# The stage behind attention with features on partitions, and attention's outputs divided by their row sums where they are made

**Trace summary.** One profiled execution on the slowest core, in us unless ns is written; L12 is line 12 of the kernel. 1 busy time (PEld: TensorE's weight loads), 2 busy tenths in 40 slices (PEclk: granted clock), 3 DMA queues, 4 the chain that ended last, 5 costly groups with the idle time before them and its releaser, 6 DMA issues. The chain is left out here.

```text
span 2433.8 us, 29903 instructions
## 1 busy us (share of the span) xinstructions
PE 2224.4 (91%) x11092; PEld 1139.3 (47%) x11092; DVE 1332.9 (55%) x2334; ACT 1107.8 (46%) x2245; POOL 1291.4 (53%) x472
## 2 busy tenths in 40 slices
PE   7997789999999999999999999887788877899998
PEld 3454444454444444454444544333544443354555
DVE  4222557777777777777676766421766665122232
ACT  0223235566666666666565656643144545211111
POOL 2000126778888888989888898975033335200000
PEclk9998689999999999999999999987678887899998
DMA  7551311110100000000000000001000300344320
GB/s 303 215 206 56 89 43 38 43 28 24 31 19 19 19 19 12 14 7 11 18 11 18 10 18 4 5 1 41 35 18 18 151 0 1 128 147 157 144 65 7
DMA packets 42170, 133.44 MB, mean 55 GB/s; under 512 B 7976, under 2 KB 21448, under 8 KB 34824
## 3 DMA queue, kind: packets, MB, share of 16 engines
q1 hardware_dynamic: 41656, 131.19, 15.8%
q10 hardware_dynamic: 384, 0.52, 0.1%
HBM read 102.26 MB, written 8.98 MB: 46 GB/s over the span
## 5 line engine op out<-in xcount | busy, mean ns | idle before, releaser
L717 DVE TENSOR_REDUCE a_tops<-ap_slot 128x1 f32<-128x512 f32 (+3 forms) x1428 | 894.5, 676 | 428.4 <-PE ap_slot L779 310.8
L655 ACT ACTIVATE a_probs<-ap_score 128x512 f32<-128x512 f32 x1404 | 773.4, 597 | 591.1 <-PE ap_score L799 554.4
L616 POOL TENSOR_TENSOR a_pair_sum<-a_pair_sum,a_probs 128x2048 f32<-128x2048 f32 (+1 forms) x168 | 663.5, 3950 | 29.1 <-ACT a_probs L655 5.9
L799 PE MATMUL ap_score<-a_qst,kst 98*128 98x512 f32 x1404 | 628.6, 455 | 7.6 <-DMA a_qst<-shift_scratch 6.5
L779 PE MATMUL ap_slot<-kst,a_qst 96*128 96x512 f32 (+3 forms) x1568 | 592.0, 403 | 25.1 <-DMA a_qst<-a_q_low 23.9
L611 POOL TENSOR_TENSOR a_pair_sum<-a_probs 128x2048 f32<-128x2048 f32 (+3 forms) x136 | 451.0, 3316 | 215.4 <-ACT a_probs L655 214.6
L799 PEld LDWEIGHTS ap_score<-a_qst,kst 98*128 98x128 f32 x1404 | 269.0, 194 | 361.2 <-issue 317.4
L813 PE MATMUL ap_o<-a_probs,nb 128*32 128x512 f32 (+3 forms) x3520 | 403.3, 531 | 6.7 <-ACT a_probs L655 5.4
L779 PEld LDWEIGHTS ap_slot<-kst,a_qst 96*128 96x128 f32 x1568 | 303.1, 197 | 89.7 <-DVE a_tops L717 29.1
L953 POOL TENSOR_TENSOR p_zprod<-p_zprod 128x1024 f32<-128x1024 f32 (+2 forms) x78 | 121.9, 1563 | 272.5 <-ACT p_zprod L977 268.4
L1574 PE MATMUL mp_near<-moe_adj,z 128*128 128x512 f32 (+1 forms) x364 | 170.0, 585 | 7.7 <-DVE m_rep L1416 7.7
(11 more groups left out here) (192 smaller groups left out, 1688.6 us busy)
## 6 DMA issues: line engine op xcount, KB each, us to landing
g_adj<-adj_main SPq DMA_DIRECT2D x12, 1792.0 KB, 6.8
moe_adj<-adj_main SPq DMA_DIRECT2D x12, 1792.0 KB, 6.8
g_adj<-adj_main SPq DMA_DIRECT2D x12, 1536.0 KB, 6.2
moe_adj<-adj_main SPq DMA_DIRECT2D x12, 1536.0 KB, 6.3
a_qst<-a_q_high SPq DMA_DIRECT2D x184, 64.0 KB, 2.0
a_qst<-a_q_low SPq DMA_DIRECT2D x96, 64.0 KB, 2.0
o_scratch<-a_o_tile SPq DMA_DIRECT2D x24, 256.0 KB, 2.7
p_o_in<-o_scratch SPq DMA_DIRECT2D x6, 1024.0 KB, 4.8
```

The lines of the kernel that those rows point to most:

```text
L616: pool.tensor_tensor(to[:, :, c0:width], to[:, :, c0:width], probs[t % PROBS][:, :, c0:width], ALU.add)\
L655: act.activation(probs[t % PROBS][:, :, j * P:(j + 1) * P], ps_score[k % 3][:].rearrange("p (e s) -> p e s", e=NE), ACT.Exp).then_inc(prob ...
L717: dve.tensor_reduce(to, at, X, ALU.max).then_inc(slot_free, 1)
L799: last = pe.matmul(to, kst[0:ROWS, n, key_tile * P:(key_tile + 1) * P], qst[u % QBUFS][0:ROWS, :, j * P:(j + 1) * P], start=True, stop=Tru ...
```

**Timings so far.**

| what | before |
|---|---|
| time, median of 3 runs | 2449.53 us (2443.78 to 2452.33) |
| time of the profiled execution | 2435.63 us |
| span of its profile | 2433.8 us |
| PE (TensorE matmuls) busy | 2224.4 us, 91% |
| DVE (VectorE) busy | 1332.9 us, 55% |
| ACT (ScalarE) busy | 1107.8 us, 46% |
| POOL (GpSimd) busy | 1291.4 us, 53% |
| stretch of the post stage in the trace | about 1682 to 2094 us, first z work at 1775, last full step to 1990 |

**Task.**

```python
x = x + gnn0(layernorm(x), adj)
sx = x_hat @ hl_w + hl_b                         # 4 heads of 32 features
qkv = softmax(scores) @ v                        # 4 experts a head, causal
qkv = where(sx == 0, 0, qkv)
gs = softmax(concat_e(qkv) @ gate_w + gate_b)    # 4 gates a head
hn = layernorm(sum_e(qkv * gs) + sx) * ln_g + ln_b        # over 32 features
f = relu(mask(hn @ fc1 + fc1_b)) @ fc2 + fc2_b            # mask: hn == 0 gives 0
fout = layernorm(mask(f) + hn) * fnorm_g + fnorm_b        # over 32 features
x = x + fout * softmax(fout @ fgate)                      # one gate a head
node = layernorm(x) @ W1                                  # 16 factors a row
z = sum_k node[:, k] * (layernorm(x) @ W2[k])             # 16 products of 128x128
x = x + relu(adj @ z + node @ b)
x = x + moe(layernorm(x))
```

**Patch.** Attention divides by its row sums itself: VectorE inverts the copied sums in place and multiplies the outputs by them before they are stored, and TensorE turns no sums. In the post stage the features of all four heads lie on partitions: norms over 32 features are products with a centring matrix and a mean matrix, with Square, Ln and Exp on ScalarE (one table set); biases and gains are columns applied on the way out of a product. GpSimd masks the attention outputs, spreads the gates' shares and adds the halves of the weighed outputs. Of the 16 products of z, ScalarE scales eight and VectorE folds the other eight onto them. The row norm uses the statistics instructions of VectorE. The loops are unrolled, the attention outputs have two buffers, the load of the next stage's weights and adjacency is issued in the first step, and the bias of the second graph layer is a product with the node factors in the last stage.

```diff
--- before
+++ after
+    ("ident", P, P), ("gate_w", P, NE * NH * NE), ("gate_b", P, NH * NE), ("centre", P, P), ("mean", P, P),
+    ("fc1", P, D), ("fc2", P, D), ("ln_g", P, 1), ("ln_b", P, 1), ("fnorm_g", P, 1), ("fnorm_b", P, 1),
+    ("fc1_b", P, 1), ("fc2_b", P, 1), ("head_eps", P, 1), ("row_eps", P, 1), ("fgateT", P, NH),
+    ("node_w", P, NODE_K), ("node_w2", P, NODE_K * D),
...
-            extra += [("sums", v) for v in range(u) if t == self.last(v) + self.LAG + 2]
...
-                held(o_copied, u + 1)
+                held(o_shared, u + 1)
                 sp.dma_start(o_scratch[b, :, n, 0:nt * P], o_tile[u % 2][:, 0:nt * P]).then_inc(o_stored[u % 2], 16)
...
-            def invert_sums(u, s):
-                b, nt, n = units[u]
-                held(slot_ready, s + 1)
-                at = ps_slot[s % SLOTS][:, 0:nt * P].rearrange("p (t e r) -> p t e r", e=NE, r=HD)[:, :, :, 0]
...
+            def invert_sums(u, part):
+                quarter = slice(part * P, (part + 1) * P)
+                held(l_copied, u + 1)
+                if part < units[u][1]:
+                    dve.reciprocal(l_tile[:, quarter], l_tile[:, quarter]).then_inc(l_inverted, 1)
+            def share_outputs(u):
+                width = units[u][1] * P
+                held(o_copied, u + 1)
+                held(l_inverted, sum(nt for _, nt, _ in units[:u + 1]))
+                dve.tensor_tensor(o_tile[u % 2][:, 0:width], o_tile[u % 2][:, 0:width], l_tile[:, 0:width], ALU.mult)\
+                    .then_inc(o_shared, 1)
...
+            for t, (parts, extra) in enumerate(plan.steps):
+                done = [v for v in range(tiles[t][0]) if t == plan.last(v) + LAG + 2]
+                for i, part in enumerate(parts):
+                    for g in part:
+                        maxima(g, plan.at["max", g])
+                    for v in done:
+                        invert_sums(v, i)
+                for v in done:
+                    share_outputs(v)
...
-            def turn_sums(u):
-                to = slot_at("sums", u)
-                held(l_copied, u + 1)
-                for j in range(units[u][1]):
-                    last = pe.transpose(to[:, j * P:(j + 1) * P], l_tile[:, j * P:(j + 1) * P], w["ident"])
...
+        def steps():
+            size = lambda b: (b, QT if b < NB else LT) if 0 <= b <= NB else None
+            for s in range(NB + 3):
+                yield size(s), size(s - 1), size(s - 2), size(s + 1)
...
+            def load(b, nt):
+                if b > 1:
+                    held(weighed_ready, QT * (b - 1))
+                for n in range(NH):
+                    sp.dma_start(o_in[b % 2][n * HD:(n + 1) * HD, :, 0:nt * P],
+                                 o_scratch[b, :, n, 0:nt * P].rearrange("(e d) s -> d e s", d=HD)).then_inc(o_landed[b % 2], 16)
...
+                if mix and mix[0] == 0:
+                    prefetch(sp)
...
+            def mask(b, nt):
+                on, cols = o_in[b % 2], slice(0, nt * P)
+                held(o_landed[b % 2], 16 * NH * (b // 2 + 1))
+                if b > 0:
+                    held(masked, b)
+                pool.tensor_scalar(kept[:, cols], sxT[:, b * BLK:b * BLK + nt * P], 0.0, 0.0, ALU.is_equal, ALU.is_equal)\
+                    .then_inc(kept_ready, 1)
+                pool.wait_ge(kept_ready, b + 1)
+                pool.tensor_tensor(on[:, :, cols], on[:, :, cols], kept[:, cols].unsqueeze(1).to_broadcast([P, NE, nt * P]),
+                                   ALU.mult).then_inc(masked, 1)
+            def share(b, j):
+                heads = slice(j * NH, (j + 1) * NH)
+                shape = [P, NE, NH, HD]
+                held(gate_ready, b + 1)
+                if QT * b + j > 1:
+                    held(gate_spread, QT * b + j - 1)
+                pool.tensor_tensor(shares[j % 2][:], gate[:, heads, :].rearrange("p n e -> p e n").unsqueeze(3).to_broadcast(shape),
+                                   gsum[:, heads].unsqueeze(1).unsqueeze(3).to_broadcast(shape), ALU.mult).then_inc(shares_ready, 1)
...
+            def add_half(b, j):
+                cols = slice(j * P, (j + 2) * P)
+                held(weighed_ready, QT * b + j + 2)
+                pool.tensor_tensor(weighed[:, 0:2, cols], weighed[:, 0:2, cols], weighed[:, 2:4, cols], ALU.add)\
+                    .then_inc(halves_added, 1)
...
+            def sum_z(b, j):
+                link = Links(pool, z_links, 2 * (QT * b + j))
+                terms = zprod[j % 2]
+                held(z_folded, 2 * (QT * b + j + 1))
+                width = NODE_K * D // 4
+                while width > D:
+                    link(pool.tensor_tensor(terms[:, 0:width], terms[:, 0:width], terms[:, width:2 * width], ALU.add))
+                    width //= 2
+                pool.tensor_tensor(z[:, b * QT + j, :], terms[:, 0:D], terms[:, D:2 * D], ALU.add).then_inc(z_summed, 1)
...
+            mask(0, QT)
+            for mix, ffn, zsum, ahead in steps():
+                if ahead:
+                    mask(*ahead)
+                if mix:
+                    for j in range(mix[1]):
+                        share(mix[0], j)
+                    add_half(mix[0], 0)
+                if zsum:
+                    sum_z(zsum[0], 0)
+                if mix and mix[1] > 2:
+                    add_half(mix[0], 2)
+                if zsum:
+                    for j in range(1, min(zsum[1], 3)):
+                        sum_z(zsum[0], j)
+                if mix:
+                    not_zero(*mix)
...
+            def scales(b, nt):
+                width = nt * P
+                held(var_ready, b + 1)
+                if b > 0:
+                    held(normed_ready, b)
+                act.activation(scale[:, 0:width], ps_var[:, 0:width], ACT.Ln, bias=w["head_eps"]).then_inc(log_ready, 1)
+                held(log_ready, b + 1)
+                act.activation(scale[:, 0:width], scale[:, 0:width], ACT.Exp, scale=-0.5).then_inc(scale_ready, 1)
...
+            def scale_z(zsum, s):
+                if not zsum or s >= 4 * zsum[1]:
+                    return
+                b, _ = zsum
+                j, half = s // 4, s % 4 // 2
+                held(z_ready, 16 * b + s + 1)
+                held(node_ready, b + 1)
+                if half == 0 and QT * b + j > 1:
+                    held(z_summed, QT * b + j - 1)
+                for i in range(4):
+                    k = 4 * half + i
+                    last = act.activation(zprod[j % 2][:, k * D:(k + 1) * D], ps_z[0][:, i * D:(i + 1) * D],
+                                          ACT.Identity, scale=node[b % 2][:, j, k:k + 1])
+                last.then_inc(z_scaled, 1)
+            act.preload_act_table_set("natural_log_exp_and_others")
+            held(pack_landed, 16)
...
+            def weigh(b, j):
+                cols = slice(j * P, (j + 1) * P)
+                held(gate_spread, QT * b + j + 1)
+                if b > 0:
+                    held(centred, b)
+                dve.tensor_tensor(weighed[:, :, cols], ps_gate[:].rearrange("p (e s) -> p e s", e=NE), o_in[b % 2][:, :, cols],
+                                  ALU.mult).then_inc(weighed_ready, 1)
+            def norm_mix(b, nt):
+                width = nt * P
+                held(scale_ready, b + 1)
+                if b > 0:
+                    held(fx_ready, b)
+                dve.scalar_tensor_tensor(normed[:, 0:width], ps_cen[:, 0:width], w["ln_g"], scale[:, 0:width],
+                                         ALU.mult, ALU.mult).then_inc(normed_ready, 1)
...
+                for j in range(nt):
+                    last = dve.bn_stats(stats[:, j, :], xres[:, b * QT + j, :])
+                link(last)
+                for j in range(nt):
+                    last = dve.bn_aggr(moments[:, j, :], stats[:, j, :])
+                last.then_inc(moments_ready, 1)
...
+            def fold_z(zsum, s):
+                if not zsum or s >= 4 * zsum[1]:
+                    return
+                b, _ = zsum
+                j, half = s // 4, s % 4 // 2
+                held(z_ready, 16 * b + s + 1)
+                held(node_ready, b + 1)
+                held(z_scaled, 8 * b + 2 * j + half + 1)
+                for i in range(4):
+                    k = 4 * half + i
+                    terms = zprod[j % 2][:, k * D:(k + 1) * D]
+                    last = dve.scalar_tensor_tensor(terms, ps_z[1][:, i * D:(i + 1) * D], node[b % 2][:, j, 8 + k:9 + k], terms,
+                                                    ALU.mult, ALU.add)
+                last.then_inc(z_folded, 1)
...
+            def spread_gates(b, j):
+                held(shares_ready, QT * b + j + 1)
+                if QT * b + j > 0:
+                    held(weighed_ready, QT * b + j)
+                for e in range(NE):
+                    last = pe.transpose(ps_gate[:, e * P:(e + 1) * P], shares[j % 2][:, e, :, :].rearrange("p n d -> p (n d)"),
```

(173 more changed lines are left out.)

652 lines of the change are left out of this document (274 added, 378 removed).

**Forecast.** The prediction took handovers between engines, none of them full, to bound the post stage. Gains of 110 us there and 17 in attention, less 4 in the last stage, took 123 off 2449.5: about 2326 us, range 2265 to 2390.

**After the run.** The edit saved 3.1% of the run time.

The kernel takes 2370.94 us (median of 4 runs, 2365.62 to 2380.74) against 2448.07 us: a ratio of 0.969, 95% interval 0.9652 to 0.9727, about 77 us less. The profiled execution took 2365.62 us, its span is 2363.7 us, 70 us less than before.

| stretch | before, us | after, us | difference |
|---|---|---|---|
| attention, from the first copy of a unit's outputs to the first load of the next stage | 1391.9 | 1426.5 | +34.6 |
| post stage, first load to first product of z | 86.8 | 86.3 | -0.5 |
| post stage, first product of z to the last z | 320.2 | 211.3 | -108.9 |
| last stage, behind the last z | 340.6 | 345.9 | +5.3 |

The account below looks back on a forecast made before the run.

Parts of the forecast that it names:

- the one for the stage behind attention: Post stage: shorter steps, filling and drain together take about 110 us off.
- the one for the last stage: Last stage: seven 512-column bias products are added, 4 us lost.
- the one for attention: Attention: TensorE loses its turns of sums and VectorE divides in its slack, 17 us gained.
- the 28 us of turns: Attention: 104 turns of 0.272 us go from TensorE, whose main wait there, 22.4 us, is for GpSimd.
- The step: Post stage: a steady step of 53 us becomes about 38 us, 15 us less.
- five steps of 15: Post stage: five steady steps each 15 us shorter, 75 us in all.
- the drain: End of the post stage: its 104 us shrink by 20 us.
- The filling: Start of the post stage: the 93 us before the first z work shrink by 15 to 20 us.
- TensorE's work in a step: Post stage: TensorE busy about 27 us of a new steady step, 41.5 us before.
- 11 us of waits: Post stage: in-order waits between engines lengthen the step to about 38 us, with TensorE at about 27.
- The 27 table loads: Post stage: 27 table loads of 1.283 us each are removed.
- The danger that was named: Post stage: GpSimd and VectorE, sharing memory, stretch; steps take 60 us, kernel about 2470 us; slower given 0.04.

**Why the prediction was right in direction and short by 45 us.**

The kernel became 77 us faster because the stage behind attention lost 109 us: in four steps of its pipeline, which took 147 us and not 221, TensorE was busy for 140 us (177 before) and idle for 7 (45 before). It did not become faster still because attention grew by 35 us, as VectorE's reciprocals keep TensorE waiting at the ends of units (a unit is a block of 512 rows and a head).

The forecast was 2326 us, with 2265 to 2390 as the range; 2371 us lies inside, and the direction is right. Of the three terms of its sum, the one for the stage behind attention came out in size, but by parts that did not all hold; the one for the last stage came out; and the one for attention had the wrong sign.

**The term that failed: attention.** It was to gain 17 us, since TensorE lost 104 turns of sums of 0.272 us and VectorE was to make the division in its slack. Attention became about 34 us longer. VectorE now inverts the sums as they lie, each in 32 copies along the partitions, over four times 128 columns a unit, and each reciprocal took 0.932 us: 3.7 us a unit and 96 us in all, where one instruction of 0.248 us had done a unit. On average VectorE had slack (73% busy over 340 us of attention), but not at the unit's end, where these passes stand between maxima whose banks TensorE needs back. TensorE's products waited 24.8 us for those maxima, and in the kernel before not at all; its weight loads waited 80.3 us for them, and 29.1 before. In six units in the middle of attention the kernel after falls behind by 3.3 to 3.4 us each. With reciprocals of 8 columns (0.19 us each) and every handover kept, the kernel took 2334.7 us, a ratio to before of 0.9569 against 0.969, attention shrank by 42 us to 1384.1, and that wait fell to 2.2 us. VectorE's cost put alone into the old attention made that kernel 81 us slower: more than here, as that kernel still turns its sums and inverts them behind the added work; how much each of these makes was not tried. So the duration of the reciprocals is the cause, shown from both sides. The average slack of an engine was taken for slack at the place where the work went.

The gain on TensorE was too high as well. Even with short reciprocals attention was only 7.8 us shorter than before, where 17 were forecast: ahead of the last two units that kernel led by 3.2 us, these two brought 8.0 at a higher clock (0.95 from 1600 us to the last copy of outputs, 0.80 before), and the end behind them took 3.4 back. Why the 28 us of turns did not come back is not shown.

Between the two sizes a reciprocal grew by 0.74 us for 120 columns, about 6.2 ns a column, where VectorE's 512-column products took 0.69 us, 1.3 ns a column with their start. The Trainium skill, VectorE: DVE Perf Modes, "First, the fixed hardware budget", says that the reciprocal is a hardware divide that iterates with a repeat count of 8; the trace fits that in kind, as 6.2 ns a column is several times the 1.3 of a product.

A smaller part of the loss is the end of attention, where the last unit's sums wait for GpSimd, are copied, inverted (3.4 us), multiplied and stored: from the last copy of outputs to the next stage's first load 17.1 us passed, 8.3 us before. Against that, the stretch ahead of it ran at a higher clock. Before, the windows view has (behind the busy times of the engines stands the granted clock)

```profile
1600.00:1678.00 78.00, 68.80 (x400) 24.34 (x398) 9.40 (x16) 42.39 (x81) 63.25 (x25) 0.80 0.01 3
```

and after, to the end of the same work,

```profile
1600.00:1703.00 103.00, 85.07 (x577) 32.63 (x576) 28.84 (x43) 59.35 (x112) 90.04 (x34) 0.97 0.01 5
```

a granted clock of 0.97, not 0.80. Over its last two units the kernel after made up 9.5 us. The clock does not always stay up there: of three other runs with the same attention two had 0.97 and 0.98 from 1600 to 1700 us, and one had 0.85 and an attention 11 us longer. Why was not tried.

**The post stage: 110 us forecast, 109 measured, by a sum whose parts did not all hold.** The step was put at 38 us and is 37.4 us. The steps before were longer than the 53 us it started from: four steps between the first products of z of neighbouring blocks took 221 us before and 147 after. So 75 us, forecast as five steps of 15, came as 74 in four steps of 18.6; only four full steps lie ahead of what the forecast counted as the drain. The filling was to shrink by 15 to 20 us and stayed at 86 us: TensorE's first product there came 14.5 us behind the issue of the first load, where in the kernel before it came 0.8 us behind: first the loads land (7.9 us), then GpSimd's mask takes 1.9 and 4.5 us. The granted clock of the filling stayed low too, 0.58 (0.61 before); the first 512-column products took about 2 us each, where the same product took 1.0 at the upper level. The drain made up for it: behind the four steps 99 us became 64, 35 less where 20 were forecast. TensorE's work in a step was put at 27 us and is 35.7; the 16 products for z alone are 17.7 of these, at 1.11 us each (a product shows as two instructions in the trace). The forecast came out at the right step because it added 11 us of waits where 1.8 us are left.

What shortened the steps: about half is busy time of TensorE (37 of the 74 us in four steps, a part of them by its clock, 0.91 and not 0.82), and half is waiting, as its products hardly wait for VectorE and ScalarE now. Followed back from the last product of z by the semaphores, the path through those steps lay on TensorE for 94 of 221 us before, on VectorE for 85 and on ScalarE for 30; after, on TensorE for 111 of 147 us, on VectorE for 17 and on ScalarE for 15. TensorE is now nearly full: 26 more products, which take 27 to 29 us, made the kernel about 25 us longer, 20 of them by the traces in this stage. Two parts of the change were weighed by themselves. Giving all 16 products of z back to ScalarE cost about 48 us by the times and 37 us by the traces of the stage, the largest part found. The statistics instructions alone, put into the old kernel, gained 13 us (ratio 0.9948). The rest, the norms as products and the features on partitions with what they spare (the mask's spreading and the one-row bias products, 73 us of TensorE before), was not taken apart, nor were the unrolled loops; of the path, time in which an engine waited for nothing that the profile shows fell from 12 to 5 us in four steps.

The 27 table loads, counted among what goes, were worth little: four loads a step put back on ScalarE, 5.2 us of it, left the full step at 37.5 us and the kernel at 0.9698 of before; only the steps in which the pipeline runs empty grew, by 4.8 us together. The Trainium skill, ScalarE: Activation LUTs, "What ACT_TABLE_LOAD costs", has about 1283 ns for one load, and the trace agrees with 1283 ns. In the full steps here the loads fell into ScalarE's waits.

**The last stage**: 4 us forecast for its bias products, 5.3 us measured.

**The danger that was named**, GpSimd and VectorE stretching each other until steps take 60 us, did not come: the new VectorE passes mostly read a product's result, and the weighing of outputs, which reads one, took 0.68 us each beside a busy GpSimd. The old squares, with both inputs in SBUF, took 2.115 us on average, 1.64 or 2.71 us each beside GpSimd's additions; in the filling, while GpSimd did nothing, the same squares took 0.69 us. That the danger stayed away for this reason is read from these rows and was not tried. The Trainium skill, GPSIMD Engine Reference, "1. Specifications", says that GpSimd shares its SBUF interfaces with VectorE and that instructions of VectorE with two SBUF inputs contend there; the trace agrees, with these numbers.

**What to carry to other kernels.**

Work moved to an engine with average slack is paid at the place where it stands: look at the one or two instructions on either side, and at how deep the buffers are that TensorE fills ahead of it. VectorE charges by column, here 6.2 ns for a reciprocal and 1.3 for a product, and the same sums took 16 columns with rows on partitions and 512 without. When TensorE is idle for a fifth of a step and no engine is full, as here before the change (44.8 of 221 us), look for work that it can be spared, for passes between its products that can be shortened, and for a long run of one in-order engine that can be split. Ask of each part whether it stands on the path: in the full steps here 5.2 us of table loads cost nothing, and 8 us of scaling cost 7.

**What the runs showed that was not expected.**

- Five microseconds of ScalarE in table loads cost a full step nothing, while eight more of scaling cost 7.0 us a step. The loads fell into its waits; the scaling stands on the path, for 26 of 175 us in four steps against 5 of 147.
- With one VectorE pass shortened, the next engine takes over: with the row norm by statistics instructions, VectorE left the path for 24 of 85 us in four steps, and ScalarE's share of it grew by 14 us.
- TensorE's stalls in attention came with short drops of its clock. In the kernel after, the granted clock is at half for 3.4 us six times between 504 and 815 us, where the kernel before has no drop; with short reciprocals there is none in that stretch, and one ahead of it, at 423 us.
